# Softmax sums of the first four chunks on TensorE instead of VectorE, in an eight-core two-layer transformer kernel

**Trace summary.** The page is one execution under the profiler, slowest core; times in us unless marked ns, Lnnn a source line. Parts: engine busy times, 40 slices in busy tenths (PEclk is TensorE's granted clock), DMA queues, the critical chain, the costliest instruction groups (busy, mean ns, idle before and its releaser), DMA issues.

```text
span 1096.8 us, 15925 instructions; the slowest of 8 cores (1089.2 to 1096.8 us)
## 1 busy us (share of the span) xinstructions
PE 1020.1 (93%) x4983; PEld 484.6 (44%) x5082; DVE 506.7 (46%) x928; ACT 413.2 (38%) x671; POOL 47.7 (4%) x68
## 2 busy tenths in 40 slices
PE   3878879899999999999999999999999999999997
PEld 1444434444444444444444444344444444444443
DVE  1364567685785859574462223423323323221123
ACT  2454265565654655554351113123312133221111
POOL 3002000000000000000204001000000000000000
PEclk9879969999999999999999999899999999999999
DMA  9966752914344853435869996313203031110001
GB/s 166 194 130 88 120 128 83 208 41 89 104 95 119 163 126 82 130 89 104 192 135 156 169 164 148 112 58 77 58 30 106 10 69 39 58 58 1 1 30 68
DMA packets 121876, 109.60 MB, mean 100 GB/s; under 512 B 80067, under 2 KB 96452, under 8 KB 121796
## 3 DMA queue, kind: packets, MB, share of 16 engines
q1 hardware_dynamic: 100596, 71.33, 24.8%
q0 software_dynamic: 21200, 37.24, 21.8%
HBM read 97.56 MB, written 25.17 MB: 112 GB/s over the span
## 4 chain that ended last, share of the span: by engine, by line
PE 75%; DVE 9%; issue 6%; DMA 4%; ACT 4%; DVEq 0%; POOL 0%; ACTq 0%; SPq 0%; another core or an unknown queue 0%; POOLq 0%
PE pb L636 26%; PE pb L652 13%; PE pb L556 9%; PE pb L578 4%; PE pb L588 4%; PE pb L563 3%; DMA arena<-xT 3%; DVE st L815 3%; PE pb L453 2%; DVE arena L910 2%; PE pb L441 2%; PE pb L583 2%; PE pb L544 2%; PE pb L402 2%; PE pb L570 2%
## 5 line engine op out<-in xcount | busy, mean ns | idle before, releaser
L636 PE MATMUL pb<-arena 128*128 128x512 bf16 x1506 | 331.7, 379 | 5.8 <-DVE arena L1053 3.8
L636 PEld LDWEIGHTS pb<-arena 128*128 128x128 bf16 x1536 | 149.7, 98 | 186.9 <-issue 7.5
L1053 DVE SCALAR_TENSOR_TENSOR arena<-pb,arena 128x512 bf16<-128x512 f32 x96 | 66.0, 691 | 233.5 <-PE pb L636 186.5
L652 PE MATMUL pb<-arena 128*128 128x512 bf16 x752 | 168.7, 384 | 3.8 <-DVE arena L977 2.9
L788 ACT ACTIVATE arena<-pb 128x512 bf16<-128x512 f32 x96 | 56.6, 597 | 224.8 <-PE pb L636 219.0
L556 PE MATMUL pb<-arena 128*128 128x512 bf16 x500 | 120.6, 381 | 1.2 <-DVE arena L822 0.6
L652 PEld LDWEIGHTS pb<-arena 128*128 128x128 bf16 x768 | 75.8, 99 | 96.0 <-issue 7.3
L815 DVE BATCH_NORM_STATS2 st<-arena 128x6 f32<-128x512 f32 x160 | 102.9, 685 | 10.2 <-DVE arena L928 2.8
L1014 DVE TENSOR_TENSOR arena<-arena 128x512 f32<-128x512 f32 (+2 forms) x136 | 87.0, 639 | 40.0 <-ACT arena L731 36.3
L731 ACT ACTIVATE arena<-pb 128x512 bf16<-128x512 f32 (+2 forms) x144 | 78.4, 556 | 25.0 <-PE pb L441 20.0
L556 PEld LDWEIGHTS pb<-arena 128*128 128x128 bf16 x512 | 49.9, 98 | 61.1 <-issue 3.4
(11 more groups left out here) (119 smaller groups left out, 871.6 us busy)
## 6 DMA issues: line engine op xcount, KB each, us to landing
arena<-x SPq DMA_DIRECT2D x32, 512.0 KB, 7.1
arena<-wgu POOLq DMA_DIRECT2D x23, 512.0 KB, 15.5
x2d<-arena SPq DMA_DIRECT2D x32, 256.0 KB, 2.4
y<-arena SPq DMA_DIRECT2D x15, 512.0 KB, 2.9
arena<-xT POOLq DMA_DIRECT2D x7, 1024.0 KB, 25.3
arena<-wdT POOLq DMA_DIRECT2D x3, 2048.0 KB, 68.9
od<-arena SPq DMA_DIRECT2D x32, 128.0 KB
arena<-od SPq DMA_DIRECT2D x16, 256.0 KB
```

The source lines that it names most:

```text
L636: mm = t.matmul(bank[:], wsb[:, ch, :], x3T[q % 2][:, ch, :], start=(ch == 0), stop=(ch == 7))
L652: mm = t.matmul(bank[:], hs[h][:, 128 * j:128 * (j + 1)], wd_blk[h // 8][:, h % 8, 512 * half:512 * (half + 1)], start=(h == 0), stop=(h = ...
```

**Old kernel.**

| what | value |
| --- | --- |
| time, median of 3 runs | 1097.69 us (1096.59 to 1099.85) |
| profiled execution, its own time | 1098.41 us |
| its span, slowest core (core 2) | 1096.8 us |
| spans of the eight cores | 1089.2 to 1096.8 us |
| PE (matmul) busy | 1020.1 us, 93% |
| DVE busy | 506.7 us, 46% |
| ACT busy | 413.2 us, 38% |
| chain that ended last, by engine | PE 75%, DVE 9%, issue 6%, DMA 4%, ACT 4% |

**Computes.**

```python
def attn0(x):                       # layer 0, one head, d_k = 128
    Q, K, V = x @ Wq, x @ Wk, x @ Wv
    logits = Q @ K.T * 128 ** -0.5
    logits = where(causal, -inf, logits)
    return softmax(logits) @ V @ Wo
x = layernorm(x + attn0(x))
x = layernorm(x + moe0(x))          # 8 experts, top 2 by token 0, rank 64
x = layernorm(x + retention1(x))    # ((x WQ)(x WK)^T * 0.99^(n-m)) (x WV), transposed and reshaped
x = layernorm(x + ffn1(x))          # silu(x Wg^T) * (x Wu^T) @ Wd^T, hidden 3072
```

**Patch.** For chunks 0 to 3 the running sum on VectorE and `rowsum` are gone. In their place, behind the product of each `pt` tile with V, PE multiplies each block of 128 queries of that tile with a bf16 column of ones and accumulates in four columns of bank 7 for each chunk; the first such step of a chunk zeroes its four columns with a product of the identity and a column of zeros. VectorE takes the reciprocal from bank 7 when the chunk's last product is done. Bank 7 is therefore out of `r_ring` until three places after chunk 3's end, and the ring has two banks till then. The exp waits for the running sum from chunk 4 on only. `R0` is 52 instead of 53, and the places of the work before it, and of a few pieces behind it, are moved by one or two. Chunks 4 to 7 keep the running sum.

```diff
-R0 = 53
-B_EARLY = (0, 4, 11, 23)
+R0 = 52
+B_EARLY = (0, 5, 12, 24)
 D_EARLY = (4, 11, 18, 31)
-D_LATE = (26, 62, 102, 152)
-P_EARLY = (0, 1, 2, 6, 7, 9, 16, 19, 21)
+D_LATE = (27, 62, 102, 152)
+P_EARLY = (1, 2, 3, 7, 8, 10, 17, 20, 22)
...
+NSUM = 4
+def rs_place(w):
+    return DONE[w] + 2 if w >= NSUM else None
+RS_FREE = DONE[NSUM - 1] + 3
...
-LN1 = -32
+LN1 = -31
-WO_0 = (14, 14, 14, 15, 16, 17, 19, 20)
-LN1_0 = (17, 22)
-X1_0 = 23
+WO_0 = (13, 13, 13, 14, 15, 16, 18, 19)
+LN1_0 = (16, 22)
+X1_0 = 25
 GATES = 22
-MID_0 = 30
-BS_0 = (34, 37, 38, 39, 40, 43, 43, 43)
-LN2_0 = (39, 45)
+MID_0 = 29
+BS_0 = (34, 36, 37, 38, 39, 40, 40, 40)
+LN2_0 = (38, 44)
-M_AT = (24, 25, 26, 27, 28, 29, 30, 31, 32, 33, 34, 37, 38, 39, 40, 42)
+M_AT = (24, 27, 28, 29, 30, 31, 32, 33, 34, 35, 36, 38, 39, 40, 41, 43)
...
 class Ring:
-    def __init__(self, banks, filled, emptied, order):
+    def __init__(self, banks, filled, emptied, order, pair=0):
-        self.slot = {key: (i % len(banks), i // len(banks) + 1) for i, key in enumerate(order)}
+        self.slot, uses = {}, [0] * len(banks)
+        for i, key in enumerate(order):
+            b = i % (len(banks) - 1) if i < pair else (i - pair) % len(banks)
+            uses[b] += 1
+            self.slot[key] = (b, uses[b])
...
             def pv(k, j):
-                t.matmul(pb[2][:, q0:512], V0[:, 128 * j:128 * (j + 1)], pt[n % 4][:, q0:512],
-                         start=(j == 0), stop=(j == 4 * k + 3)).then_inc(pv_mm, 1)
+                mm = t.matmul(pb[2][:, q0:512], V0[:, 128 * j:128 * (j + 1)], pt[n % 4][:, q0:512],
+                              start=(j == 0), stop=(j == 4 * k + 3))
+                if k < NSUM:
+                    if j == 0:
+                        if k:
+                            t.wait_ge(rinv_sb, k)
+                        t.matmul(pb[7][:, 4 * k:4 * k + 4], ident[:], ones_b[:, 1:5], start=True, stop=False)
+                    for c in range(q0 // 128, 4):
+                        mm = t.matmul(pb[7][:, 4 * k + c:4 * k + c + 1], pt[n % 4][:, 128 * c:128 * (c + 1)],
+                                      ones_b[:, 0:1], start=False, stop=(j == 4 * k + 3 and c == 3))
+                mm.then_inc(pv_mm, 1)
...
                     if n >= 4:                                   # ScalarE, ahead of exp
                         s.wait_ge(pv_mm, n - 3)
-                        s.wait_ge(acc_sb, n - 3)
+                    if n >= first_step(NSUM) + 4:
+                        s.wait_ge(acc_sb, n - 3 - first_step(NSUM))
...
             for p in range(NP):                                  # VectorE
+                for w in range(NSUM):
+                    if p == pv_done(w):
+                        v.wait_ge(pv_mm, first_step(w + 1))
+                        v.reciprocal(rinv[:, 4 * w:4 * w + 4], pb[7][:, 4 * w:4 * w + 4]).then_inc(rinv_sb, 1)
...
                     pr = pt[n % 4]
+                    if k < NSUM:
+                        continue
                     v.wait_ge(ex_sb, n + 1)
```

More of the change, by code:

```diff
@@ L27 @@
 KB = 1024
-R0 = 53
-B_EARLY = (0, 4, 11, 23)
+R0 = 52
+B_EARLY = (0, 5, 12, 24)
 D_EARLY = (4, 11, 18, 31)
 B_LATE = (-7, 29, 62, 104)
-D_LATE = (26, 62, 102, 152)
-P_EARLY = (0, 1, 2, 6, 7, 9, 16, 19, 21)
-P_LATE = (-13, -12, -10, 15, 17, 19, 50, 52, 54, 90, 92, 95)
+D_LATE = (27, 62, 102, 152)
+P_EARLY = (1, 2, 3, 7, 8, 10, 17, 20, 22)
+P_LATE = (-13, -12, -10, 15, 17, 19, 50, 52, 54, 89, 91, 94)
 BEGIN = B_EARLY + tuple(R0 + i for i in B_LATE)
@@ L172, in r_groups, with r_order @@
     return keys + ([("T", n - 1, g // 2)] if n else [])
-def r_order():
+def r_order(end=NP):
     order = []
-    for p in range(NP):
+    for p in range(end):
         order += r_groups(p) + [("wo", 0, i // 2, i % 2) for i in range(8) if p == wo_at(0, i)]
@@ L188, in m_order @@
                 order.append(("qkv"[PROJ[w].index(p)], w))
-        for w in range(NW):
-            if p == DONE[w] + 2:
+        for w in range(NSUM, NW):
+            if p == rs_place(w):
                 order.append(("rs", w))
@@ L330, in build_F @@
         vsc = e(nc.sbuf_tensor("vsc", [128, 4], F32))
+        ones_b = e(nc.sbuf_tensor("ones_b", [128, 8], BF16))
         ones_f = e(nc.sbuf_tensor("ones_f", [128, 1], F32))
@@ L366, in build_F @@
         r_ring = Ring(pb[5:8], [sem(f"r_mm{i}") for i in range(3)],
-                      [sem(f"r_ev{i}") for i in range(3)], r_order())
+                      [sem(f"r_ev{i}") for i in range(3)], r_order(), len(r_order(RS_FREE)))
         m_ring = Ring(pb[3:5], [sem(f"m_mm{i}") for i in range(2)],
                       [sem(f"m_ev{i}") for i in range(2)], m_order())
-        sc_mm, ex_sb, acc_sb, pv_mm, ot_sb = map(
-            sem, ("sc_mm", "ex_sb", "acc_sb", "pv_mm", "ot_sb"))
+        sc_mm, ex_sb, acc_sb, pv_mm, ot_sb, rinv_sb = map(
+            sem, ("sc_mm", "ex_sb", "acc_sb", "pv_mm", "ot_sb", "rinv_sb"))
         bn1, ln1_mv, ln1_rs, ln1_nb, x1_sb = map(sem, ("bn1", "ln1_mv", "ln1_rs", "ln1_nb", "x1_sb"))
@@ L439, in score @@
                 if n == 0:
-                    t.wait_ge(cst_dve, 5)
+                    t.wait_ge(cst_dve, 7)
                 mm = t.matmul(pb[n % 2][:, q0:512], KT[:, 128 * j:128 * (j + 1)],
@@ L452, in pv @@
                 q0 = max(0, 128 * (j - 4 * k))
-                t.matmul(pb[2][:, q0:512], V0[:, 128 * j:128 * (j + 1)], pt[n % 4][:, q0:512],
-                         start=(j == 0), stop=(j == 4 * k + 3)).then_inc(pv_mm, 1)
+                mm = t.matmul(pb[2][:, q0:512], V0[:, 128 * j:128 * (j + 1)], pt[n % 4][:, q0:512],
[9 more added lines that the diff above has]
+                mm.then_inc(pv_mm, 1)
             def rowsum(k):
-                t.wait_ge(acc_sb, first_step(k + 1))
-                if k == 0:
-                    t.wait_ge(cst_dve, 5)
+                t.wait_ge(acc_sb, first_step(k + 1) - first_step(NSUM))
                 m_ring.wait_free(t, ("rs", k))
@@ L532, in group @@
                 kind, n = key[0], key[1]
+                if r_ring.slot[key] == (2, 1):
+                    t.wait_ge(rinv_sb, NSUM)
                 if kind in ("X1", "X2"):
@@ L901, in wo_half @@
             def wo_half(k, j, h):
-                if j == h == 0:
+                if j == h == 0 and k < NSUM:
+                    v.wait_ge(rinv_sb, k + 1)
+                elif j == h == 0:
                     m_ring.wait_emptied(v, ("rs", k))
@@ L989, in dve_prog @@
             v.memset(ones_f[:], 1.0).then_inc(cst_dve, 1)
+            v.memset(ones_b[:, 1:8], 0.0).then_inc(cst_dve, 1)
+            v.memset(ones_b[:, 0:1], 1.0).then_inc(cst_dve, 1)
             v.memset(epsc[:], LN_EPS).then_inc(cst_dve, 1)
@@ L997, in dve_prog @@
             v.tensor_scalar(maskA, yb[1][:, 0:512], 0.0, None, OP.is_ge).then_inc(cst_dve, 1)
-            v.wait_ge(cst_dve, 5)
+            v.wait_ge(cst_dve, 7)
             for p in range(NP):
+                for w in range(NSUM):
+                    if p == pv_done(w):
+                        v.wait_ge(pv_mm, first_step(w + 1))
+                        v.reciprocal(rinv[:, 4 * w:4 * w + 4], pb[7][:, 4 * w:4 * w + 4]).then_inc(rinv_sb, 1)
                 for key in r_groups(p):
@@ L1005, in dve_prog @@
                     pr = pt[n % 4]
+                    if k < NSUM:
+                        continue
                     v.wait_ge(ex_sb, n + 1)
                     if j == 0:
-                        if k >= 2:
+                        if k >= NSUM + 2:
                             m_ring.wait_filled(v, ("rs", k - 2))
@@ L1011, in dve_prog @@
                     else:
-                        v.wait_ge(acc_sb, n)
+                        v.wait_ge(acc_sb, n - first_step(NSUM))
                         a = acc[k % 2][:, q0:512]
@@ L1015, in dve_prog @@
                 for w in range(NW):
-                    if p == DONE[w] + 2:
+                    if p == rs_place(w) and w >= NSUM:
                         m_ring.wait_filled(v, ("rs", w))
```

**Forecast.** Up to about 152 us PE waits for VectorE; behind that PE is nearly always busy. Terms -6.7 + 1.9 + 0.7 = -4.1 us gave 1093.6 us, range 1086 to 1100.

**Outcome.** The edit hardly moved the run time (-0.2%).

Over 20 runs each, the changed kernel took 1097.03 us (median) and the kernel before 1098.69 us. The ratio is 0.998, with a 95% interval of 0.9972 to 0.9988: 0.2% faster, or 2.2 us (0.002 of 1098.69). The medians are over all twenty runs, the ratio leaves out the few in a slower state, in which the cores of one die show a lower granted clock.

A forecast was written before the change was run, and what follows sets the result against it.

The forecast's parts named there:

- The relief of VectorE, 6.7 us: Up to about 152 us: sums leaving VectorE free 3.63 us between chunk 0's Wo evictions, 3.07 us ahead of router's broadcast and gather.
- one bank fewer costs perhaps one eviction: Ring for Wo and M: losing one bank costs an estimated 0.7 us, from a sum of 1.48 us for two.
- My rival, a wait at every Wo half and M group, 12.6 us: Two-bank ring: PE waits 0.7 us at eight Wo halves and ten M groups, time 1105 us; slower overall given 0.16.
- The products on PE, +1.9 us: PE before about 152 us: 140 one-column products cost about 5.95 us, four old row sums save 4.1 us; it counts.
- the gain is carried to the end: Behind about 152 us PE is nearly always busy, so only the start of the steady stretch can move much.
- an upside for PE's clock: From 100 to 125 us TensorE's granted clock was 0.93; a PE that waits less may be granted more; kept in range.

**Why the prediction was too high.**

The direction was right and the size was not: I forecast 1093.6 us, 4.1 us faster, and 2.2 us came. The main cause of the small gain, shown by a run, is the PSUM bank that the sums occupy. With VectorE's additions left out, the new places and three banks, the kernel was 7.4 us faster than before (ratio 0.9933, interval 0.992 to 0.9946); the same kernel with the ring cut to two banks was 3.3 us faster (0.997, 0.9957 to 0.9982). The bank takes 4.1 us back; the intervals of the two ratios leave about 2 to 6 us (an estimate).

- **The relief of VectorE, 6.7 us, was about right.** I had added up the additions that stood between the evictions of Wo and those ahead of the router's gather. With the additions left out and nothing else moved, Q of chunk 0 started 6.1 us earlier and the time fell by 4.8 us (interval 3.1 to 6.7); with the new places it fell by 7.4 us.
- **The step that failed was "one bank fewer costs perhaps one eviction", 0.7 us.** It measured 4.1 us at a free VectorE in the new places, and 1.6 us at a VectorE that still had the sums, in the old places. That the free VectorE and not the places raises the price is supported, though not shown alone, by a third pair: in the old places at a free VectorE, two banks, with the sums kept in the third and 20 of the 136 products left, took the ratio from 0.9956 to 1.001. I priced the bank on rows with VectorE loaded, but the change frees VectorE and takes the bank at once.

  The freed VectorE and the earlier places bring Wo forward to where the residual rows have not landed: Wo's first product moved from 49.8 to 47.2 us and its first eviction only from 51.8 to 50.8, and VectorE's wait for that DMA rose from 0.6 to 5.9 us (means of eight cores). Then the number of free banks decides how far PE gets. PE works through its products in program order, so the third half of Wo, waiting for a bank, also held the scores of the next chunk: 5.5 us in the slowest core, 3.9 in the mean.

  The transposes of x1, which I had left out of the term, pay too: in the two kernels that differ by the bank alone they took 5.5 us in place of 3.8 (mean of eight cores), and of the 4.2 us by which the index for the router's gather came later only 1.4 were there when x1 started. At the loaded VectorE, PE's waits for a bank at Wo and the transposes grew by about as much (2.2 us against 2.5), but x1 started no later (61.9 us for 62.0).

  The Trainium skill, "TensorE: Matmul & The Clock Gate", Step-by-step, says that matmuls stay in program order and only weight loads are pulled ahead; the trace agrees as to the order, PE doing no product behind the standing third half of Wo for those 5.5 us; its weight load was not pulled ahead either, it too stood 5.99 us and started at 51.24, 0.03 us before the product.
- **My rival, a wait at every Wo half and M group, 12.6 us, was the right place in part and the wrong count.** About one half of Wo per core waits in the changed kernel, and M waits for no bank at all; the two-bank ring alone cost 1.6 us in the old kernel.
- **The products on PE, +1.9 us, did not show on the path.** With 116 of the 136 left out the changed kernel gained 0.25% in place of 0.2%, and in the old places the kernel without them was no faster (ratio 1.001 against 0.9993). I had also overpriced them: 0.34 us for eight is a merged row that ends with the last product's own 0.163 us. Four take 0.24 us and eight 0.34, so one more costs 0.025 us, and 140 come to 3.5 us (an estimate, at the clock of those rows), about what the four old row sums cost.
- **That the gain is carried to the end was right from Q on in the relief, and not in full in the change.** In the relief alone 6.1 us at Q were 6.2 at the feed-forward. In the changed kernel 6.6 us at the router's index became 3.9 at Q and 1.6 at the feed-forward; 1.24 of the last step is one new wait of a projection for a bank behind Q. Read from that trace alone, the new places would look like the cause. The runs say otherwise: with the additions left out the kernel was 7.4 us faster in the new places and 4.8 in the old, and with the late places put back the new wait is gone, but Q starts 2.3 us later and the time is the same (0.9983).

The sum as measured: 7.4 us of relief with the new places, less 4.1 for the bank, leaves 3.3; the changed kernel has 2.2. The remaining 1.1 us, for the products and the new way of closing the sums (one wait of 0.96 us for a reciprocal is in the trace), lies within the intervals and stays open. I had kept an upside for PE's clock, and the granted clock did rise: from 30 to 150 us it averaged 0.85 before and 0.88 in the changed kernel, against 0.93 with three banks and 0.90 with two in the pair that differs by the bank alone. What that is worth in time, and how much of the bank's 4.1 us goes through it, no run separates. That the residual load would have to move for the rest of the gain was read from the traces only; it was not tried.

**What to carry to other kernels.**

When a change takes a buffer and frees an engine in one go, price the buffer in the state after the change: what the freed engine does earlier runs into the next late thing, here a load, and the buffer count then says how long an in-order engine stands behind it. Count every user of the buffer: here the transposes, left out of the forecast, paid as well. A PSUM bank used for sixteen columns of sums is a whole stage of a ring. And where several parts move together, test them in pairs: here the sums' move and the new places showed nothing one by one (0.9993 and 1.0005) and 0.998 together, though at the edge of what the intervals tell apart.

**What the runs showed of the hardware.**

One-column bf16 products with a fresh 128 by 128 weight load each mostly followed one another 0.025 to 0.029 us apart at a granted clock of 1.00 (0.24 us for four, 0.34 for eight), far closer than the 0.096 us that the trace gives for one such load alone. The Trainium skill, "TensorE: Matmul & The Clock Gate", Back-to-back issue gap, gives an issue floor of about 25 ns for 1 to 64 columns; the trace agrees with its 0.025 us.
